# Register loads without bounds checks, waits counted from the data, and two chunks' sums on TensorE

## The chip, the cores and the metric

The kernel runs on one core of one Trainium2 chip. The metric is the device time of one execution in microseconds (us); lower is better. The engines of the core work side by side, each through its own instructions in order: PE (TensorE, matmuls), DVE (VectorE), ACT (ScalarE), POOL (GpSimd, here mostly the issuer of indirect transfers) and SP (SyncE, which only issues transfers and reads registers). They wait for each other on semaphores.

## The reference, cut to what matters

The input x is 8 x 4 batches of 128 tokens of 128 features. Each batch passes an attention block whose weights are modulated by a condition vector, then a feed-forward layer of eight experts. Each token goes to the two experts with the highest logits, and the two results are added.

```python
topk_vals, topk_idx = jax.lax.top_k(logits, TOP_K)          # TOP_K = 2
topk_w = jax.nn.softmax(topk_vals, axis=-1)
for e in range(E):                                          # E = 8
    cw = jnp.sum(topk_w * (topk_idx == e), axis=-1)
    y = jax.nn.gelu(x @ W1[e].T + b1[e], approximate=False) @ W2[e].T + b2[e]
    out = out + cw[:, None] * y
z = out + x
mu = jnp.mean(z, axis=-1, keepdims=True)
var = jnp.mean(jnp.square(z - mu), axis=-1, keepdims=True)
z = (z - mu) * jax.lax.rsqrt(var + LN_EPS) * ln_w + ln_b    # then added to the block's input
```

So the end of the computation is, for each token: expert result one + expert result two + the token itself, the mean and variance of that, the normalisation, and the addition of the input.

## The kernel before

The 32 batches are worked in C = 8 chunks of J = 4 batches (512 tokens). For each chunk, attention and the choice of experts run on PE, DVE and ACT. POOL then scatters the chunk's rows, two for each token, with indirect transfers (L317) into `xs` in device memory, where every expert has a region of its own. Tiles of 128 rows of one expert are the unit of expert work. Which tiles are full after a chunk depends on the data, so DVE writes lists of tiles (`list_slots`, L639) into `slot_tab`: for each slot a tile and its expert. There are K = 71 slots, more than there can be tiles. Slots 0 to 48 belong to the lists up to the seventh chunk; slots 49 to 56 and 57 to 70 belong to the last two lists, which both need the scatter of the last chunk.

For each slot, SP reads the tile's number into a register (L237), issues the load of the tile into `xg`, reads the expert's number (L239) and issues the load of that expert's first weights (`load_slot`, L230; the issues themselves stand at the helper's line L209). There are NX = 24 buffers for tiles. PE transposes the tile (`tokens_in`, L809, at the helper's line L744), reads the expert's number into a register of its own (L815), multiplies by the first weights (`up`, L825) and by the second (`down`, L839, with the bias at L841). ACT copies the transposed tile (L415), applies the activation (L423) and scales the result (L431). POOL scatters the 128 result rows back to token order into `yd` (L323). The order of slots is the same on all engines and written out by `places`.

A `value_load` with `min_val` and `max_val` reads a register and checks the value against the bounds when it runs.

The end: SP, having issued all 71 slots, waits until the slots that can hold a chunk's rows are in `yd`, and loads the chunk's rows, two for each token, into `yg` (`results_in`, L248). The limits of these waits are constants: slot 62 for chunks 0 to 6, slot 70 for chunk 7. DVE then does four chunks at a time: `total` (L667) adds the two results and the token and takes the statistics (L672, L673, L676, L679), and `inverse_deviations` (L682) works out the scale of 16 batches at once. ACT scales (`scale_results`, L490), DVE multiplies and adds the input (`finish`, L695), and SP stores. `shift_residual` (L660) is done by DVE before, while the last slots run. All of DVE's work is in program order: all totals of chunks 0 to 3, their deviations, totals of chunks 4 to 7, their deviations, eight finishes.

Of the kernel before, what the change touches and what calls it, by code (L numbers as in the profile page):

```python
# [18 lines left out]

def adaln_ffn(nc, x, xt, heads, small, w1s, w2t, norm, b2, out):  # L20


# [10 lines left out]
    N, B, F = x.shape  # L33
# [5 lines left out]
    J = 4  # L39
    C = B // J  # L40
    R = H // 2 + 1
    TOP = 2
# [10 lines left out]
    SCALE = 1.0 / math.sqrt(D)  # L53
    NOWHERE = 1.0

    def known(r):
# [26 lines left out]
    with ExitStack() as ctx:  # L83
# [61 lines left out]
        slotno = sb("slotno", [128, LISTS, 2])  # L145
        slot_tab = sb("slot_tab", [128, LISTS, 2], i32)
        W1B = FF + Q
        xg = sb("xg", [128, NX, W])
# [14 lines left out]
        def up_weights(n):  # L163
# [4 lines left out]
            return w1b[:, m % NB], m - NB  # L168

        spare = kT[:, :, :].rearrange("p j n -> p (j n)")  # L170
        stats = spare[:, 0:6 * B].rearrange("p (b k) -> p b k", k=6)
# [13 lines left out]
        def tiles(p):  # L185
            return p[:, :].rearrange("p (j n) -> p j n", j=J)

        names = ["heads_in", "small_in", "norm_in", "b2_in", "b2_kept", "b2_placed", "w2_in", "filled", "fill_set", "one_set",
                 "const0", "const1", "squared", "b2_split", "style_ps", "style_ready", "dsum_ps", "std_ready",
# [3 lines left out]
                 "slots_ready", "xg_ps", "xgT_ready", "h_ps", "h_ready", "y_ps", "y_ready",  # L193
                 "res_in", "x_shifted", "dev_ready", "scaled", "fin_ready", "out_done", "dve_chain"]
        s = {n: sem(n) for n in names}
# [9 lines left out]
        with nc.Block() as block:  # L205
            @block.sync
            def _(sp):
# [22 lines left out]
                def load_slot(n):  # L230
# [4 lines left out]
                    if n >= NX:  # L235
                        sp.wait_ge(y_out[(n - NX) % NY], 16 * ((n - NX) // NY + 1))
                    tile = sp.value_load(slot_tab[p:p + 1, r, 1:2], min_val=0, max_val=TILES - 1)  # L237
                    load(xg[:, n % NX], xs[bass.ds(tile * 128, 128), :], xg_in[n % NX])
                    expert = sp.value_load(slot_tab[p:p + 1, r, 0:1], min_val=0, max_val=E - 1)  # L239
                    weights, used = up_weights(n)  # L240
# [7 lines left out]
                def results_in(c):  # L248

                    if c == 0:  # L250
                        sp.wait_ge(s["o_ps"], J * (C + 1))
                    last = K if c == C - 1 else TOP * J * (C - 1) + E - 1
                    for u in range(NY):
                        sp.wait_ge(y_out[u], 16 * len(range(u, last, NY)))
                    rows = yd[c * 128 * J * TOP:(c + 1) * 128 * J * TOP, :]
                    load(yg[:, c], rows.rearrange("(p j t) f -> p j t f", j=J, t=TOP), y_in[c])
# [5 lines left out]
                for n in range(K):  # L262
                    load_slot(n)
                for c in range(C):
                    results_in(c)
# [7 lines left out]
            def _(pool):  # L273
# [13 lines left out]
                GP.iota(region[:, :], [[CAP * 128, E]], base=0, channel_multiplier=0, **exact)  # L287
                GP.iota(full[:, 0], [[CAP, E]], base=0, channel_multiplier=0)
                target = zrow[:, :, :, F].bitcast(i32).rearrange("p (c j) t -> p c j t", j=J)
                for c in range(C):  # L290
# [54 lines left out]
            def _(act):  # L345
# [144 lines left out]
                def scale_results(c):  # L490
                    act.wait_ge(s["dev_ready"], 1 + c // (C // 2))
                    for j in range(J):
                        b = c * J + j
                        last = A.activation(res[:, c, j], yg[:, c, j, 0], ACT.Identity, scale=y1[:, b], bias=nb[:, b])  # L494
                    last.then_inc(s["scaled"], 1)
# [5 lines left out]
            def _(dve):  # L501
# [137 lines left out]
                def list_slots(n):  # L639
# [18 lines left out]
                                    ).then_inc(s["slots_ready"], 1)  # L658

                def shift_residual(c):  # L660
                    if c == 0:
# [5 lines left out]
                def total(c):  # L667

                    b = c * J
                    dve.wait_ge(y_in[c], 16)  # L670
                    dve.wait_ge(s["z_ready"], c + 1)
                    link(V.tensor_tensor(out=yg[:, c, :, 0], in0=yg[:, c, :, 0], in1=yg[:, c, :, 1], op=ALU.add))  # L672
                    link(V.tensor_tensor(out=yg[:, c, :, 0], in0=yg[:, c, :, 0], in1=zrow[:, b:b + J, 0, 0:F],  # L673
                                         op=ALU.add))
                    for j in range(J):
                        last = V.bn_stats(out=stats[:, b + j], in_=yg[:, c, j, 0])  # L676
                    link(last)
                    for j in range(J):
                        last = V.bn_aggr(out=mv[:, b + j], in_=stats[:, b + j])  # L679
                    return last  # L680
# [52 lines left out]
                list_slots(C - 1)  # L733
                list_slots(C)
                for c in range(C):
                    shift_residual(c)
# [3 lines left out]
            def _(pe):  # L740
# [68 lines left out]
                def tokens_in(n):  # L809
# [4 lines left out]
                    transpose(pxg, xg[:, n % NX, 0:F]).then_inc(s["xg_ps"], 1)  # L814
                    expert_of[n] = pe.value_load(slot_tab[p:p + 1, c, 0:1], min_val=0, max_val=E - 1)  # L815

# [71 lines left out]
                places(C + 1, 0, LAST + 2 - (C + 1) * PLACES)  # L888


# [33 lines left out]
```

## Time and profile before

| what | us |
|---|---|
| time, median of 3 runs | 380.67 |
| lowest and highest | 379.96, 381.6 |
| profiled execution | 381.71 |
| its span, first to last instruction | 380.0 |
| PE busy | 263.6 (69%) |
| DVE busy | 272.3 (72%) |
| ACT busy | 221.4 (58%) |
| POOL busy | 171.3 (45%) |

The span is what the trace covers; the profiled execution took 1.71 us more than it. Busy shares are means over stages with different limits. The chain of waits follows the work that ended last back from the end, and at each step names the engine, queue or transfer that the next step waited for; "SPq" is the queue of SP's own instructions, "issue" is time for which the profile shows no cause.

### The profile page before, as it was taken

The page shows a single profiled execution, that of the slowest core. Times are in us where ns is not written, and L with a number is a line of the kernel's source. Part 1 is how long each engine was busy: PE and PEld are TensorE (multiplying, and loading weights), DVE is VectorE, ACT ScalarE, POOL GpSimd, SP SyncE. Part 2 cuts the span into 40 slices and gives each one's busy share as a digit, 9 for nine tenths or more (in the row PEclk, how much of TensorE's full clock was granted, in tenths as well). Part 3 has the DMA queues.
Part 4 walks back from the last instruction along what each step waited for, and adds up shares of the span by engine and source line. Part 5 has one row for each costly group of instructions (what it writes and reads, how often), then busy time and mean ns, then how long its engine had stood idle before and what let it go on. Part 6 is the DMA issues. An engine that isn't in the chain of part 4 may idle for free.

```text
span 380.0 us, 7562 instructions
## 1 busy us (share of the span) xinstructions
PE 263.6 (69%) x2022; PEld 235.0 (62%) x2022; DVE 272.3 (72%) x499; ACT 221.4 (58%) x649; POOL 171.3 (45%) x168
## 2 busy tenths in 40 slices
PE   4125724755759988988997997799787999891000
PEld 2005604645648986976995997698677888791000
DVE  3679999999999989988998995942900000019996
ACT  3342351454468599588689756748563676670632
POOL 6000008308408736855874872786773444443000
PEclk9999955866958999999999998999998999996555
DMA  6999994101156176136527515623755666686016
GB/s 239 405 420 415 412 423 191 43 35 37 54 149 170 44 181 167 48 88 165 128 64 169 155 50 121 170 74 93 186 147 141 172 167 167 158 265 257 31 34 187
DMA packets 35219, 62.90 MB, mean 166 GB/s; under 512 B 5389, under 2 KB 18911, under 8 KB 34923
## 3 DMA queue, kind: packets, MB, share of 16 engines
q1 hardware_dynamic: 29851, 52.11, 45.4%
q0 software_dynamic: 4320, 8.47, 6.3%
q10 hardware_dynamic: 1008, 1.84, 1.4%
q8 instruction: 19, 0.31, 0.4%
q14 instruction: 21, 0.17, 0.2%
HBM read 34.33 MB, written 28.52 MB: 165 GB/s over the span
## 4 chain that ended last, share of the span: by engine, by line
DVE 34%; PE 24%; issue 12%; SPq 10%; ACT 10%; DMA 5%; POOL 3%; ACTq 0%; POOLq 0%
DVE av L574 8%; PE pH L825 6%; DVE prod L538 5%; PE pY L839 5%; SPq L209 5%; DVE SF L540 4%; PE pO L771 4%; PE pZ L771 4%; SPq L237 3%; SPq L239 3%; DMA xg<-xs 2%; ACT h L423 2%; DVE kT L676 2%; POOL xs L317 2%; DVE av L673 1%
## 5 line engine op out<-in xcount | busy, mean ns | idle before, releaser
L317 POOL DMA_INDIRECT xs<-zrow,row_x x64 | 78.9, 1233 | 96.6 <-DVE zrow L605 78.0
L323 POOL DMA_INDIRECT yd<-yb,xg x71 | 86.6, 1220 | 77.1 <-ACT yb L431 53.8
L839 PE MATMUL pY<-w2T,h 128*128 x568 | 76.9, 279 | 6.6 <-ACT yb L431 4.4
L423 ACT ACTIVATE h<-pH,w1b 128x128 f32<-128x128 f32 x224 | 64.6, 380 | 23.6 <-PE pH L825 23.6
L839 PEld LDWEIGHTS pY<-w2T,h 128*128 128x128 f32 x568 | 70.6, 195 | 9.1 <-issue 9.1
L574 DVE TENSOR_TENSOR av<-pair 128x2048 f32<-128x2048 f32 x32 | 71.2, 2287 | 0.3
L825 PE MATMUL pH<-xgT,w1b 128*128 128x128 f32 x448 | 65.7, 293 | 7.2 <-issue 3.7
L825 PEld LDWEIGHTS pH<-xgT,w1b 128*128 128x128 f32 x448 | 58.5, 204 | 13.5 <-issue 10.9
L672 DVE TENSOR_TENSOR av<-av 128x512 f32<-128x512 f32 x8 | 5.3, 668 | 64.8 <-DMA av<-yd 64.6
L771 PE MATMUL pO<-ident,av 128*128 128x128 f32 x256 | 35.8, 301 | 8.5 <-DVE av L574 8.5
L538 DVE TENSOR_TENSOR prod<-pX,pair 128x4608 f32<-128x4608 f32 x8 | 39.6, 4952 | 2.8 <-ACT pair L376 2.8
L540 DVE TENSOR_REDUCE SF<-prod 128x576 f32<-128x4608 f32 x8 | 39.6, 4954 | 0.3
L771 PEld LDWEIGHTS pO<-ident,av 128*128 128x128 f32 x256 | 32.9, 157 | 9.8 <-issue 6.5
L771 PE MATMUL pZ<-ident,av 128*128 128x128 f32 x256 | 32.4, 282 | 0.0
L431 ACT ACTIVATE yb<-pY,xg 128x128 f32<-128x128 f32 x71 | 27.7, 390 | 4.9 <-PE pY L841 4.9
L771 PEld LDWEIGHTS pZ<-ident,av 128*128 128x128 f32 x256 | 30.3, 148 | 0.1
L744 PE MATMUL pG<-ident,xg 128*128 128x128 f32 x71 | 20.7, 292 | 10.9 <-DMA xg<-xs 7.3
L395 ACT ACTIVATE oT<-pO,style 128x128 f32<-128x128 f32 x16 | 5.9, 368 | 30.2 <-PE pO L771 30.2
L415 ACT COPY xgT<-pG 128x128 f32<-128x128 f32 x71 | 19.6, 276 | 5.3 <-PE pG L744 5.2
L494 ACT ACTIVATE av<-av,kT 128x128 f32<-128x128 f32 x32 | 12.5, 480 | 16.4 <-DVE kT L692 16.4
L754 PE MATMUL pX<-xT,small_sb 128*128 128x512 f32 x16 | 13.2, 923 | 11.4 <-DVE SF L540 11.2
L744 PEld LDWEIGHTS pG<-ident,xg 128*128 128x128 f32 x71 | 10.1, 142 | 17.6 <-DMA xg<-xs 9.3
(135 smaller groups left out, 364.9 us busy)
## 6 DMA issues: line engine op xcount, KB each, us to landing
xs<-fill SPq DMA_DIRECT2D x21, 780.0 KB, 13.2
w1b<-in_w1s_dram SPq DMA_DIRECT2D x56, 258.0 KB, 2.9
xg<-xs SPq DMA_DIRECT2D x71, 65.0 KB, 2.4
av<-yd SPq DMA_DIRECT2D x8, 512.0 KB, 6.9
prod<-in_w1s_dram SPq DMA_DIRECT2D x8, 258.0 KB, 2.8
w2T<-in_w2t_dram SPq DMA_DIRECT2D x1, 2048.0 KB, 24.9
xall<-in_x_dram SPq DMA_DIRECT2D x1, 2048.0 KB, 28.9
out_dram<-av SPq DMA_DIRECT2D x8, 256.0 KB, 2.2
```

The source lines that it names most:

```text
L317: GP.indirect_dma_start(xs, index, zrow[:, c * J + j, t, :], None).then_inc(scattered[c], 16)
L323: GP.indirect_dma_start(yd, index, yb[:, n % NY, :], None, bounds_check=C * 128 * J * TOP - 1, oob_is_err=False).then_inc(y_out[n % NY], 16)
L415: A.copy(xgT[:, n % 2], pxg).then_inc(s["xgT_ready"], 1)
L423: last = A.activation(h[:, n % 2, q], pH[n % 2][:, 128 * q:128 * q + 128], ACT.Gelu, bias=weights[:, FF + q:FF + q + 1])
L431: A.activation(yb[:, n % NY], py, ACT.Copy, scale=xg[:, n % NX, F + 1:F + 2]).then_inc(s["y_ready"], 1)
L538: link(V.tensor_tensor(out=prod[:, :, :, :], in0=tiles(pX).unsqueeze(2).broadcast_to([128, J, R, F]), in1=window(c % 2, 0, J, R), op=ALU.m ...
L540: V.tensor_reduce(out=SF[:, :, 0, :, 0:R].rearrange("p j h s -> p j s h"), in_=prod[:, :, :, :].rearrange("p j r (h d) -> p j r h d", d=D) ...
L574: V.tensor_tensor(out=av[:, j].rearrange("p s (h d) -> p s h d", d=D), in0=p, in1=v, op=ALU.mult).then_inc(s["av_ready"], 1)
L744: return PE.transpose(dst, src, ident[0:n, 0:n])
L771: last = PE.matmul(tiles(pOZ[j % 2])[:, j], av[:, j, d], ident[:, :], start=d == 0, stop=d == H - 1, is_transpose=True)
L825: last = PE.matmul(pH[u][:, 128 * q:128 * q + 128], weights[:, 128 * q:128 * q + 128], xgT[:, u], start=True, stop=True)
L839: PE.matmul(py, h[:, u, q], w[:, bass.ds(expert * (Q * F) + q * F, F)], start=q == 0, stop=False)
```

## The change

Three things are changed.

- The loads of tile and expert numbers on SP and PE lose their bounds, and with them the check.
- The limits of the waits in `results_in` are no longer constants. DVE works out (`count_needed`) for each chunk which slot is the last that holds a row of it, and from that the value that each of the four `y_out` semaphores has then. SP reads 16 such values into registers, four for each of chunks 3, 5, 6 and 7, after its last slot, and waits on them ahead of chunks 0, 4, 6 and 7. These 16 loads keep bounds. POOL writes one more small constant at the start.
- For chunks 6 and 7, PE adds the two results and the token in PSUM, with three matmuls by the identity (`sums`), after its last slot. DVE takes the statistics, and ACT the values to scale, from PSUM; the two additions of `total` fall away for these chunks.

```diff
+        turn_of = sb("turn_of", [128, NY])
+        last_row = sb("last_row", [128, C, E], i32)
+        last_tile = sb("last_tile", [128, C, E], i32)
+        needed = sb("needed", [128, C])
+        through = sb("through", [128, C, NY], i32)
+        rounds = sb("rounds", [128, C, NY], i32)
+        landed = sb("landed", [128, C, NY], i32)
...
+        left = SF[:, :, :, :, :].rearrange("p j a h s -> p (j a h s)")
+        holds = left[:, 0:C * LISTS * E].rearrange("p (c r e) -> p c r e", c=C, r=LISTS)
+        shift = left[:, 1024:1024 + LISTS * E].rearrange("p (r e) -> p r e", e=E)
+        slot_of = left[:, 1280:1280 + C * E].rearrange("p (c e) -> p c e", e=E)
...
+        summed = {C - 2: pX, C - 1: pO}
+
+        def whole(c):
+
+            return tiles(summed[c]) if c in summed else yg[:, c, :, 0]
...
-                    tile = sp.value_load(slot_tab[p:p + 1, r, 1:2], min_val=0, max_val=TILES - 1)
+                    tile = sp.value_load(slot_tab[p:p + 1, r, 1:2])
...
-                    expert = sp.value_load(slot_tab[p:p + 1, r, 0:1], min_val=0, max_val=E - 1)
+                    expert = sp.value_load(slot_tab[p:p + 1, r, 0:1])
...
-                    if c == 0:
-                        sp.wait_ge(s["o_ps"], J * (C + 1))
-                    last = K if c == C - 1 else TOP * J * (C - 1) + E - 1
                     for u in range(NY):
-                        sp.wait_ge(y_out[u], 16 * len(range(u, last, NY)))
+                        if c in until:
+                            sp.wait_ge(y_out[u], until[c][u])
...
                 for n in range(K):
                     load_slot(n)
+                sp.wait_ge(s["o_ps"], J * (C + 1))
+                sp.wait_ge(s["needs_ready"], 1)
+                until, done = {}, 0
+                for c in (C // 2 - 1, C - 3, C - 2, C - 1):
+                    until[done] = [sp.value_load(landed[0:1, c, u:u + 1], min_val=16,
+                                                 max_val=16 * len(range(u, K, NY))) for u in range(NY)]
+                    done = c + 1
                 for c in range(C):
                     results_in(c)
...
+                GP.iota(turn_of[:, :], [[-1, NY]], base=int(FAR) - OFFSET * CAP + NY - 1, channel_multiplier=0, **exact)
...
-                        last = A.activation(res[:, c, j], yg[:, c, j, 0], ACT.Identity, scale=y1[:, b], bias=nb[:, b])
+                        last = A.activation(res[:, c, j], whole(c)[:, j], ACT.Identity, scale=y1[:, b], bias=nb[:, b])
...
+                def count_needed():
+
+                    link(V.tensor_scalar(out=last_row[:, :, :], in0=base[:, :, :], scalar1=127.0, scalar2=None,
+                                         op0=ALU.add))
+                    link(V.tensor_scalar(out=last_tile[:, :, :], in0=last_row[:, :, :], scalar1=7, scalar2=None,
+                                         op0=ALU.logical_shift_right))
+                    link(V.tensor_tensor(out=shift[:, :, :], in0=first[:, 1:LISTS + 1], in1=full[:, 0:LISTS],
+                                         op=ALU.subtract))
+                    every = [128, C, LISTS, E]
+                    link(V.tensor_tensor(out=holds[:, :, :, :],
+                                         in0=full[:, 1:LISTS + 1].unsqueeze(1).broadcast_to(every),
+                                         in1=last_tile[:, :, :].unsqueeze(2).broadcast_to(every), op=ALU.is_ge))
+                    link(V.scalar_tensor_tensor(out=holds[:, :, :, :], in0=holds[:, :, :, :], scalar=-FAR,
+                                                in1=shift[:, :, :].unsqueeze(1).broadcast_to(every),
+                                                op0=ALU.mult, op1=ALU.add))
+                    link(V.tensor_reduce(out=slot_of[:, :, :], in_=holds[:, :, :, :].rearrange("p c r e -> p c e r"),
+                                         axis=AX.X, op=ALU.min))
...
+                    V.tensor_scalar(out=landed[:, :, :], in0=rounds[:, :, :], scalar1=16.0, scalar2=None, op0=ALU.mult
+                                    ).then_inc(s["needs_ready"], 1)
...
                 def total(c):
 
                     b = c * J
-                    dve.wait_ge(y_in[c], 16)
-                    dve.wait_ge(s["z_ready"], c + 1)
-                    link(V.tensor_tensor(out=yg[:, c, :, 0], in0=yg[:, c, :, 0], in1=yg[:, c, :, 1], op=ALU.add))
-                    link(V.tensor_tensor(out=yg[:, c, :, 0], in0=yg[:, c, :, 0], in1=zrow[:, b:b + J, 0, 0:F],
-                                         op=ALU.add))
-                    for j in range(J):
-                        last = V.bn_stats(out=stats[:, b + j], in_=yg[:, c, j, 0])
+                    if c in summed:
+                        dve.wait_ge(s["sum_ps"], 1 + list(summed).index(c))
+                    else:
+                        dve.wait_ge(y_in[c], 16)
+                        dve.wait_ge(s["z_ready"], c + 1)
...
+                    for j in range(J):
+                        last = V.bn_stats(out=stats[:, b + j], in_=whole(c)[:, j])
...
                 list_slots(C)
+                count_needed()
                 for c in range(C):
                     shift_residual(c)
...
-                    expert_of[n] = pe.value_load(slot_tab[p:p + 1, c, 0:1], min_val=0, max_val=E - 1)
+                    expert_of[n] = pe.value_load(slot_tab[p:p + 1, c, 0:1])
...
+                def sums(c):
+
+                    pe.wait_ge(y_in[c], 16)
+                    for n, part in enumerate((yg[:, c, :, 0], yg[:, c, :, 1], zrow[:, c * J:c * J + J, 0, 0:F])):
+                        last = PE.matmul(tiles(summed[c]), ident[:, :], part, start=n == 0, stop=n == 2)
+                    last.then_inc(s["sum_ps"], 1)
+
+                pe.wait_ge(s["s_ready"], C)
+                pe.wait_ge(s["z_ready"], C)
+                for c in summed:
+                    sums(c)
```

## Rows read from the trace of the kernel before

**Rows 1.** The page: the chain's shares by engine; granted TensorE clock in 40 slices.
```profile
PEclk9999955866958999999999998999998999996555
...
DVE 34%; PE 24%; issue 12%; SPq 10%; ACT 10%; DMA 5%; POOL 3%; ACTq 0%; POOLq 0%
```

**Rows 2.** The chain in order of time: start, duration (us), what.
```profile
200.60 0.47 issue
...
284.31 0.27 SPq L237
...
286.61 0.27 SPq L237
...
335.29 0.33 SPq L209
...
336.11 4.03 DMA av<-yd
```

**Rows 3.** SP by line: operation, count: duration ns min/median/max, first and last start.
```profile
L237 SPq TENSOR_LOAD <-slot_tab x71: 262/268/470, 71.9 to 333.4; - x71
L237 SPq FUSED_REGOPS  x71: 152/152/178, 72.4 to 333.7; - x71
L237 SPq SEQ_ASSERT  x71: 18/18/37, 72.6 to 333.9; - x71
...
L209 SPq FUSED_REGOPS  x142: 46/46/51, 72.7 to 335.1; - x142
```

**Rows 4.** Timeline of PE: start, duration, line, out<-in, [idle before <-releaser].
```profile
262.60 0.33 PE L744 MATMUL pG<-ident,xg 128*128 128x128 f32 x1
...
290.99 0.28 PE L744 MATMUL pG<-ident,xg 128*128 128x128 f32 x1
291.10 1.06 PE L825 MATMUL pH<-xgT,pair 128*128 128x128 f32 x8
...
292.94 0.28 PE L744 MATMUL pG<-ident,xg 128*128 128x128 f32 x1
...
316.26 0.33 PE L744 MATMUL pG<-ident,xg 128*128 128x128 f32 x1 [0.26 <-DMA xg<-xs]
...
317.02 1.13 PE L825 MATMUL pH<-xgT,prod 128*128 128x128 f32 x8 [0.43 <-ACT xgT L415]
```

**Rows 5.** Timeline of DVE in the last 40 us.
```profile
340.16 0.69 DVE L672 TENSOR_TENSOR av<-av 128x512 f32<-128x512 f32 x1 [64.55 <-DMA av<-yd]
...
358.82 0.66 DVE L672 TENSOR_TENSOR av<-av 128x512 f32<-128x512 f32 x1
...
360.24 0.87 DVE L676 BATCH_NORM_STATS2 kT<-av 128x6 f32<-128x128 f32 x4
...
376.60 0.69 DVE L701 TENSOR_TENSOR av<-av,xall 128x512 f32<-128x512 f32 x1
```

**Rows 6.** POOL's scatters (by line; one beside the shifts, timeline) and the shifts.
```profile
L317 POOL DMA_INDIRECT xs<-zrow,row_x x64: 954/963/2023, 56.3 to 281.9; - x64
...
273.14 1.50 POOL L317 DMA_INDIRECT xs<-zrow,row_x  x1 [0.30 <-issue]
...
L663 DVE TENSOR_TENSOR xall<-xall,norm_sb x8: 684/684/686, 270.7 to 274.9; 128x512 f32<-128x512 f32 x8
```

**Rows 7.** A matmul of 128x512: timeline at full clock, chain at low clock.
```profile
205.18 1.08 PE L754 MATMUL pX<-xT,small_sb 128*128 128x512 f32 x2
...
7.35 2.09 PE pX L754 x2
```

**Rows 8.** Groups by line and shape: busy us, mean ns of one.
```profile
L626 DVE TENSOR_SCALAR ended<-base 128x8 int32<-128x8 f32 x7 | 1.2, 165 | 0.0
...
L613 DVE TENSOR_TENSOR base<-pR,base 128x8 f32<-128x8 f32 x7 | 1.2, 165 | 9.3 <-PE pR L804 9.3
```

**Rows 9.** Transfers from 333 to 352 us: GB/s in 40 slices of 0.475 us.
```profile
GB/s 76 214 70 148 322 116 72 48 191 442 319 379 388 302 345 328 405 397 393 371 408 406 415 423 405 397 406 406 423 355 139 52 9 0 0 0 103 181 233 397
```

More of the change, by code:

```diff
@@ L54, in adaln_ffn @@
     NOWHERE = 1.0
+    FAR = 65536.0
     def known(r):
@@ L193, in adaln_ffn @@
                  "slots_ready", "xg_ps", "xgT_ready", "h_ps", "h_ready", "y_ps", "y_ready",
-                 "res_in", "x_shifted", "dev_ready", "scaled", "fin_ready", "out_done", "dve_chain"]
+                 "res_in", "x_shifted", "needs_ready", "dev_ready", "scaled", "sum_ps", "fin_ready", "out_done", "dve_chain"]
         s = {n: sem(n) for n in names}
@@ L658, in list_slots @@
                                     ).then_inc(s["slots_ready"], 1)
+                def count_needed():
[14 more added lines that the diff above has]
+                                         axis=AX.X, op=ALU.min))
+                    link(V.tensor_tensor(out=slot_of[:, :, :], in0=slot_of[:, :, :], in1=last_tile[:, :, :],
+                                         op=ALU.add))
+                    link(V.tensor_reduce(out=needed[:, :], in_=slot_of[:, :, :], axis=AX.X, op=ALU.max))
+                    link(V.tensor_tensor(out=through[:, :, :], in0=needed[:, :].unsqueeze(2).broadcast_to([128, C, NY]),
+                                         in1=turn_of[:, :].unsqueeze(1).broadcast_to([128, C, NY]), op=ALU.add))
+                    link(V.tensor_scalar(out=rounds[:, :, :], in0=through[:, :, :], scalar1=2, scalar2=None,
+                                         op0=ALU.logical_shift_right))
+                    V.tensor_scalar(out=landed[:, :, :], in0=rounds[:, :, :], scalar1=16.0, scalar2=None, op0=ALU.mult
+                                    ).then_inc(s["needs_ready"], 1)
                 def shift_residual(c):
@@ L669, in total @@
                     b = c * J
-                    dve.wait_ge(y_in[c], 16)
-                    dve.wait_ge(s["z_ready"], c + 1)
-                    link(V.tensor_tensor(out=yg[:, c, :, 0], in0=yg[:, c, :, 0], in1=yg[:, c, :, 1], op=ALU.add))
-                    link(V.tensor_tensor(out=yg[:, c, :, 0], in0=yg[:, c, :, 0], in1=zrow[:, b:b + J, 0, 0:F],
-                                         op=ALU.add))
+                    if c in summed:
[3 more added lines that the diff above has]
+                        dve.wait_ge(s["z_ready"], c + 1)
+                        link(V.tensor_tensor(out=yg[:, c, :, 0], in0=yg[:, c, :, 0], in1=yg[:, c, :, 1], op=ALU.add))
+                        link(V.tensor_tensor(out=yg[:, c, :, 0], in0=yg[:, c, :, 0], in1=zrow[:, b:b + J, 0, 0:F],
+                                             op=ALU.add))
                     for j in range(J):
-                        last = V.bn_stats(out=stats[:, b + j], in_=yg[:, c, j, 0])
+                        last = V.bn_stats(out=stats[:, b + j], in_=whole(c)[:, j])
                     link(last)
```

## The prediction

> **What bounds the kernel now.** I read the chain of waits first, because every engine is busy two thirds of the time and none is full. By engine the chain is split over DVE, PE, the SP queue and unexplained issue time [rows 1]. The change acts near the end, so I read the chain in order of time there. The last scatter of tokens has landed at 284.31 us. From there to 335.62 the chain is the SP queue alone, issuing two transfers for each of 22 slots (49 to 70, by the slot list in the code), 2.30 us a slot [rows 2]. Then comes the first load of summed-up rows from yd (336.11, landing 4.03 later), and from 340.16 DVE runs without a real gap to 377.29 [rows 2, 5]: eight totals, two blocks of inverse deviations, eight finishes. PE works beside it and isn't on this chain. So the end is: SP loop, then one landing (T0 = 340.16), then 37.1 us of DVE, then the last store. Whatever moves T0 or shortens DVE's totals moves the end one for one.
>
> **The change part by part.**
>
> *Unchecked loads on SP.* A checked load of a register is a TENSOR_LOAD of 0.268, a FUSED_REGOPS of 0.152 and a SEQ_ASSERT of 0.018; the address arithmetic (46 ns) is a row of its own at the DMA's line [rows 3]. I take it that the 0.152 and the 0.018 go, with the gaps of about 0.03 behind each: 0.23 a load. The bounds are 0.17 (the two durations alone) and 0.26. There are two loads a slot, so the pace goes from 2.30 to 1.84 us, and over 22 slots SP saves 44 x 0.23 = 10.1 us (7.5 to 11.4). Nothing stops SP from running ahead: its tile buffers go back 24 slots, its weight buffers are fresh or long read, and 322 KB per 1.84 us is 175 GB/s, while the eight yd loads later move about 400 GB/s [rows 9].
>
> *Unchecked loads on PE.* When PE waits for the next tile, it pays the load openly: the transpose starts at 316.26 and the next matmul at 317.02, 0.76 later, where 0.11 is enough when the load was done ahead (290.99 to 291.10) [rows 4]. Removing 0.2 of that counts only where PE is on the chain. In the middle of the run the chain passes such a gap once in each of three chunks (pieces like that of 200.60 [rows 2], the others 31 us apart before it): 0.6 us earlier. One more stands at the first slot of the list before the last (tile awaited, transpose at 262.60 [rows 4]): SP issues it 0.23 earlier and PE continues 0.2 sooner, and POOL's row of scatters that ends in 284.31 starts from that slot's result: 0.4. Bounds for the two together: 0 to 2.
>
> *Worked-out waits.* Before, chunks 0 to 6 wait for slots 0 to 62 and chunk 7 for all 71. I routed the reference's inputs with its own formulas: expert 5 gets 119 rows in all, less than one tile of 128, so its only tile stays open to the end and is slot 58. Chunks 0 to 4 therefore need slot 58, chunk 5 needs 59, chunk 6 needs 60 and chunk 7 needs 66 (67 to 70 are empty). The waits hardly loosen, and they weren't what held SP: before, it stood at the first load 0.49 after its last slot [rows 2]. At PE's unhindered pace of 1.95 us a slot [rows 4], slot 58 is out by about 313 and slot 66 by about 331, before SP arrives in either version. The gain from the waits is nothing for chunks 0 to 6; the last load follows the others at once instead of waiting for slot 70, and before nobody was late for it.
>
> *Their price.* The limits come from `landed`, and SP reads 16 of them, **checked** (these keep their bounds), after the last slot and ahead of the first yd load. This is serial: 16 x (0.268 + 0.152 + 0.018 + three gaps, in all 0.53) = 8.5 us (7.0 by durations alone, 9.6 at 0.60). Queued behind it are all eight yd loads, and DVE waits for the first. So the 10.1 that SP wins is nearly spent again: 1.6 is left.
>
> *count_needed on DVE.* Eleven operations ahead of the residual shifts, some 4 us (eight small ones at about 0.2 [rows 8], three over 576 elements at 0.76, by the shifts' 684 ns for 512 [rows 6]), where DVE has nothing else to do until T0. Its result is ready about 275, long before SP asks. But it runs while POOL issues the scatters on the chain. During the shifts (two inputs in SBUF, 270.71 to 275.6) a POOL issue takes 1.50 where the median is 0.963 [rows 6]. The shifts only move later within POOL's list; count_needed adds some 1.8 us of two-input operations that are not tiny, a third of the shifts, which lengthen two or three issues by 1.2 in all: 0.4 us, bounds 0 and 1.2. The Trainium skill says the same against this change: by SBUF — State Buffer, section "Who interferes with whom", a DVE instruction with two SBUF inputs contends with a GpSimd instruction that reads SBUF. That POOL's issue here lengthens by half agrees; the page calls such a block full, and by that the shift would be worth up to the 1.8 us of count_needed, 1.4 more than I take.
>
> *Sums on PE.* DVE's totals of chunks 6 and 7 lose both adds: from 358.82 to 360.24, 1.42 each [rows 5], together 2.84. bn_stats then reads PSUM. DVE operations of 128x8 take 165 ns from PSUM and from SBUF alike [rows 8], so I charge 0.1 for eight of them, with bounds 0 and 0.5. By the Trainium skill's VectorE: DVE Perf Modes, section "The TRN2 errata", a PSUM source costs VectorE 120 cycles against 58 at 0.96 GHz; by that it would be an estimated 0.5 us and the end 0.4 later than my sum. On PE a sum is three matmuls of 128x512 in two halves each: 1.08 us (0.91 pipelined) at full clock, 2.09 at the low one [rows 7]. PE has been idle for some 10 us then, and the clock falls to 0.5 after its work in the row of granted clock [rows 1], so I count the first sum at 2.09. The seventh load (chunk 6) lands about 8 us behind the first (six of 512 KB at 400 GB/s [rows 9]), near 346. At the low clock throughout, the sums end at 352.2 and 358.5; at the clock that comes back, about 353.5 for both. DVE asks at T0 + 18.66 and T0 + 19.9 [rows 5], 356.3 and 357.5. So they are hidden, at worst 1.0 short.
>
> *The iota on POOL at the start* is hidden: the chain there is input loads and PE.
>
> **The sum.** The last list starts at 284.31 - 0.6 - 0.4 + 0.4 = 283.7. SP's loop then takes 51.3 - 10.1, to 324.9; register loads, to 333.4; waits and issue as before, 0.5, to 333.9. Landing: the first took 4.03 with weight loads just ahead of it [rows 2]; now SP has issued nothing for 9 us, so I take 3.75 (bounds 3.3, which is 512 KB at 400 GB/s and some 2 us of way, and 4.03). T0 = 337.65, 2.5 earlier. DVE is 2.84 - 0.1 = 2.7 shorter. Together 5.2: the span goes from 380.0 to 374.8, the profiled execution from 381.71 (1.71 of it outside the span) to 376.5. That execution lies 1.04 above the median of the runs, so the median goes from 380.67 to 375.5.
>
> **The rivals.** (a) *Slower: the register loads eat more than the loop gives.* Place: SP between the last slot and the first yd load. If unbounded registers need more address arithmetic, or if the check was hidden under the DMA issue, a load saves s instead of 0.23. The end moves by 44 x (0.23 - s): it breaks even at s = 0.11, and at s = 0 T0 comes 7.6 us late and the time is 385.6. For it: the assert row alone is 18 ns, and only the FUSED_REGOPS has weight. Against it: loads, checks and issue stand strictly one after another on SP [rows 2, 3]. (b) *Nothing to measure:* one more operation and gap per DMA for the address, about 0.10, so s = 0.13: 44 x 0.10 = 4.4 back, 379.9. For it: one 46 ns operation per DMA is there now with known bounds. (c) *More:* PE's shorter load shows at two places in each of seven chunks, not at one in three: 14 x 0.23 = 3.2, less the 0.6 counted, so 372.9. For it: the chain spends 24% on PE [rows 1]; against it: between those places it runs through ACT and DVE, which don't change. (d) *The sums are late:* low clock (+1.0), PSUM reads (+0.4), landings a little later under load (+0.6): 377.5.
>
> **How the numbers follow.** Forecast 375.5 with chance 0.55, (c) 0.13, (d) 0.12, (b) 0.10, (a) 0.10. The forecast's own bounds, SP loop 7.5 to 11.4 and register loads 7.0 to 9.6, give about 3 us to either side. The range goes from 371.8 to 379.8; it leaves out (a) and most of (b). 0.5% is 1.9 us, about what a measurement of this kernel can tell from no change. Faster than 378.8: the forecast, (c) and (d), 0.78 after a little taken off for their tails; within 0.5%: 0.12, mostly (b); slower: 0.10, (a).
>
> **What would show it.** The pace of SP in the last list (1.84 us a slot) and no FUSED_REGOPS of 152 ns at the two loads; 16 checked loads of about 0.53 in a row between the last slot and the first yd load; T0 near 337.7 with DVE gapless behind it; no wait of DVE for the sums of chunks 6 and 7, whose totals take 1.2 instead of 2.62; POOL's scatters ending near 283. It is wrong if SP's pace stays above 2.1, if the 16 loads take under 6 or over 10 us, or if DVE stands before chunk 6.

## The result and the profile after

The change made the kernel slower: 396.18 us as the median of four runs (394.49 to 397.81), where the kernel before, on the same chip, took 380.31 (379.45 to 381.6). The ratio is 1.0414, with a 95% interval of 1.036 to 1.0468. The forecast was 375.5 with a range up to 379.8, so sign and range were both wrong. The profiled execution of after took 394.49 with a span of 392.8 us, against 381.71 and 380.0 before: 12.8 us more.

The page of after, with the granted clock and the chain's shares by engine:

```profile
PEclk9999955966859999999999999899999999999875
...
PE 52%; DVE 25%; issue 9%; ACT 9%; DMA 2%; POOL 2%; ACTq 0%; SPq 0%; POOLq 0%
```

PE has gone from 24% of the chain [rows 1] to 52%, and the SP queue from 10% to nothing. The clock is no reason there: it stands at its full level, 2.4 GHz, through the whole last list (granted clock 1.00 from 295 to 368 us). Next, PE's timeline in the last list (start, duration, line, what):

```profile
300.40 0.30 PE L801 MATMUL pG<-ident,xg 128*128 128x128 f32 x1
300.89 1.13 PE L882 MATMUL pH<-xgT,pair 128*128 128x128 f32 x8 [0.19 <-issue]
301.86 1.35 PE L896 MATMUL pY<-w2T,h 128*128 x8
303.15 0.23 PE L898 MATMUL pY<-b2p,ones_b 128*128 x1
303.28 0.30 PE L801 MATMUL pG<-ident,xg 128*128 128x128 f32 x1
```

From one slot's transpose to the next is 2.88 us now; before, with nothing to wait for, it was 1.95 [rows 4]. What releases the only gap in it is "issue": PE waited for no other engine and no transfer. The bare instructions of PE's queue tell what it did instead. Here are PE's queue rows of after by line (operation, count, duration in ns as min/median/max, first and last start); L872 is the register load, L896 and L898 the matmuls of `down` that use it:

```profile
L872 PEldq TENSOR_LOAD <-slot_tab x71: 296/305/492, 75.8 to 359.6; - x71
L896 PEldq FUSED_REGOPS  x568: 37/108/186, 86.9 to 367.8; - x190
L896 PEldq SEQ_ASSERT  x284: 18/18/24, 87.2 to 367.7; - x142
L898 PEldq FUSED_REGOPS  x142: 37/105/173, 88.8 to 368.2; - x142
L898 PEldq SEQ_ASSERT  x71: 18/18/18, 89.0 to 368.2; - x71
```

And the same lines of before, where they are L815, L839 and L841:

```profile
L815 PEldq TENSOR_LOAD <-slot_tab x71: 296/304/486, 76.1 to 336.9; - x71
L815 PEldq FUSED_REGOPS  x71: 146/151/165, 76.7 to 337.3; - x71
L815 PEldq SEQ_ASSERT  x71: 18/18/24, 76.9 to 337.5; - x71
L839 PEldq FUSED_REGOPS  x284: 46/46/51, 87.1 to 342.6; - x142
L841 PEldq FUSED_REGOPS  x71: 46/46/46, 87.6 to 342.8; - x71
```

The check at the load is gone (no FUSED_REGOPS and no SEQ_ASSERT at L872). But each slot has five addresses that depend on the expert's number, four of weights and one of the bias, and each of these has grown from one FUSED_REGOPS of 46 ns to two of 37 to 186 ns and an assert. One check a slot has become five: 71 asserts have become 355.

On SP the same edit did what was meant. SP's rows of after (L257 and L259 the two loads of a slot, L229 the address of the transfer, L286 the 16 reads of `landed`):

```profile
L257 SPq TENSOR_LOAD <-slot_tab x71: 262/266/472, 71.5 to 333.7; - x71
...
L259 SPq TENSOR_LOAD <-slot_tab x71: 262/272/492, 72.6 to 335.0; - x71
...
L229 SPq FUSED_REGOPS  x142: 46/46/55, 72.0 to 335.3; - x142
...
L286 SPq TENSOR_LOAD <-landed x16: 261/268/378, 335.9 to 344.5; - x16
L286 SPq FUSED_REGOPS  x16: 147/147/169, 336.2 to 344.9; - x16
L286 SPq SEQ_ASSERT  x16: 18/18/33, 336.4 to 345.1; - x16
```

There is no check at the loads and the address arithmetic is the one operation of 46 ns that it was before [rows 3]. The 16 reads stand behind the last slot, from 335.9 to 345.1. Last, the end, first in the chain (start, duration, what), then in DVE's timeline:

```profile
295.29 0.27 SPq L257
...
366.60 1.79 PE pY L896 x8
368.40 0.17 PE pY L898
368.57 4.45 PE pX L951 x6
373.01 2.59 PE pO L951 x6
```

```profile
348.90 0.69 DVE L728 TENSOR_TENSOR av<-av 128x512 f32<-128x512 f32 x1 [57.22 <-DMA av<-yd]
...
373.05 0.89 DVE L732 BATCH_NORM_STATS2 kT<-pX 128x6 f32<-128x128 f32 x4 [5.76 <-PE pX L951]
...
375.63 0.89 DVE L732 BATCH_NORM_STATS2 kT<-pO 128x6 f32<-128x128 f32 x4 [1.27 <-PE pO L951]
```

The last list starts at 295.29, where it started at 284.31 [rows 2]; PE finishes its slots at 368.57 and only then sums chunks 6 and 7, and DVE waits 5.76 and 1.27 us for the two sums. The first sum takes 4.45 us and the second 2.59: from 368.6 to 371 the granted clock is 0.50 (1.2 GHz), after PE had stood 0.95 us ahead of its last slot, and it is back at 1.00 for the second. So about 1.9 of the 5.76 us are the clock's; the rest is the late end of the slots. In us against before: list start +10.98; SP's loop of 22 slots, to the end of its last transfer's issue, 40.48 in place of 51.31, so -10.83; reads and the way to the first load +9.06; landing -0.47; so T0, the start of DVE's totals, is 8.74 later. From there DVE's totals are shorter by 2.8 and its waits longer by 7.0. That is +12.9, against the span's +12.8. T0 isn't on the chain of after, though: DVE's wait of 5.76 for the first sum means that T0 could have come that much later and the end would have been the same.

### The profile page after: what moved, and what is told of

It is laid out like the page before. It is cut to its first block, busy times and chain, and to the rows that moved or that the text cites. A ratio compares the mean times of both kernels' runs of the same rounds, so it can differ in the third digit from the quotient of the medians.

```text
span 392.8 us, 7918 instructions
## 1 busy us (share of the span) xinstructions
PE 301.3 (77%) x2034; PEld 249.2 (63%) x2034; DVE 275.0 (70%) x506; ACT 225.1 (57%) x649; POOL 171.0 (44%) x169
## 3 DMA queue, kind: packets, MB, share of 16 engines
q10 hardware_dynamic: 1008, 1.84, 1.4%
## 4 chain that ended last, share of the span: by engine, by line
PE 52%; DVE 25%; issue 9%; ACT 9%; DMA 2%; POOL 2%; ACTq 0%; SPq 0%; POOLq 0%
PE pY L896 18%; PE pH L882 14%; DVE av L600 7%; DVE prod L564 5%; PE pZ L828 4%; PE pO L828 4%; DVE SF L566 4%; PE pG L801 2%; PE pY L898 2%; DVE av L754 1%; ACT pair L416 1%; ACT L449 1%; ACT L416 1%; PE pR L845 1%; PE pZ L836 1%
## 5 line engine op out<-in xcount | busy, mean ns | idle before, releaser
L349 POOL DMA_INDIRECT yd<-yb,xg x71 | 85.7, 1207 | 102.7 <-ACT yb L457 79.3
L896 PE MATMUL pY<-w2T,h 128*128 x568 | 97.8, 299 | 9.6 <-ACT yb L457 6.0
L896 PEld LDWEIGHTS pY<-w2T,h 128*128 128x128 f32 x568 | 78.6, 192 | 25.1 <-issue 15.4
L882 PEld LDWEIGHTS pH<-xgT,w1b 128*128 128x128 f32 x448 | 57.5, 201 | 12.9 <-issue 12.9
L728 DVE TENSOR_TENSOR av<-av 128x512 f32<-128x512 f32 x6 | 4.0, 669 | 57.2 <-DMA av<-yd 57.2
L457 ACT ACTIVATE yb<-pY,xg 128x128 f32<-128x128 f32 x71 | 26.8, 377 | 25.6 <-PE pY L898 25.6
L811 PE MATMUL pX<-xT,small_sb 128*128 128x512 f32 x16 | 13.3, 926 | 11.4 <-DVE SF L566 11.2
L441 ACT COPY xgT<-pG 128x128 f32<-128x128 f32 x71 | 18.8, 265 | 0.1
L898 PE MATMUL pY<-b2p,ones_b 128*128 x71 | 16.1, 227 | 0.2
L380 ACT ACTIVATE zT<-pZ,small_sb,demod 128x128 f32<-128x128 f32 x32 | 12.0, 456 | 6.0 <-PE pZ L836 6.0
```

What stands on the lines that cost most here:

```text
L349: GP.indirect_dma_start(yd, index, yb[:, n % NY, :], None, bounds_check=C * 128 * J * TOP - 1, oob_is_err=False).then_inc(y_out[n % NY], 16)
L457: A.activation(yb[:, n % NY], py, ACT.Copy, scale=xg[:, n % NX, F + 1:F + 2]).then_inc(s["y_ready"], 1)
L882: last = PE.matmul(pH[u][:, 128 * q:128 * q + 128], weights[:, 128 * q:128 * q + 128], xgT[:, u], start=True, stop=True)
L896: PE.matmul(py, h[:, u, q], w[:, bass.ds(expert * (Q * F) + q * F, F)], start=q == 0, stop=False)
L898: PE.matmul(py, ones_b[:, :], bias[:, bass.ds(expert * F, F)], start=False, stop=True).then_inc(s["y_ps"], 1)
```

## The experiments

**Theory A:** the register without bounds makes PE check at every use, and that alone makes the change slower; the other parts do what was forecast. **The rivals:** the 16 reads and the later first load take the time, with PE's rows a side effect off the chain; SP's unbounded addresses cost; the sums on PE or `count_needed` cost. The first four runs separate these, the others measure the remaining parts one by one. All ratios are to before, with their 95% interval.

**e1: after, with PE's bounds put back.**

```diff
-  expert_of[n] = pe.value_load(slot_tab[p:p + 1, c, 0:1])
+  expert_of[n] = pe.value_load(slot_tab[p:p + 1, c, 0:1], min_val=0, max_val=E - 1)
```

> The change, with the bounds on PE's load of the expert's number put back; all else as changed. Theory A (without bounds on the register, every one of PE's five dynamic addresses in a slot gets arithmetic and a check of its own, and PE's slots take 2.9 us instead of 2.0): the last list starts near 284, SP's loop takes 40, T0 is near 338 and the sums of chunks 6 and 7 are ready in time: span 374 to 376, time 375 to 377. Rival B (the 16 register loads and the counted waits on SP are what costs): no gain from this, still 390 or more. Rival C (count_needed beside POOL's scatters, or the faster issue of SP against PE's weights): the last list still starts 6 or more us later than before, 382 to 390.

Measured: 375.44 us (374.15 to 376.62), ratio 0.9844 [0.9798, 0.989]. One line takes 20.7 us off after's median (22.0 when each is taken against the before that was measured with it, 380.31 and 381.6), and what is left looks like the forecast's 375.5. That the two agree to 0.1 is in part luck: the gain on its own before is 6.2 us, where the forecast had 5.2. The forecast's steps appear one by one in the chain (list start, last slot's second transfer, first read, first yd load, T0):

```profile
282.35 0.27 SPq L257
...
322.14 0.33 SPq L229
...
322.58 0.27 SPq L286
...
332.04 3.76 DMA av<-yd
335.83 0.70 DVE av L728
```

SP takes 40.1 us for 22 slots (1.82 a slot), the reads and the way to the load 9.6, the landing 3.76. PE now waits 6.5 us for the yd load before its first sum, in place of DVE waiting for PE.

**e2: before, with only PE's bounds dropped.**

```diff
-  expert_of[n] = pe.value_load(slot_tab[p:p + 1, c, 0:1], min_val=0, max_val=E - 1)
+  expert_of[n] = pe.value_load(slot_tab[p:p + 1, c, 0:1])
```

> The kernel before, with only the bounds on PE's load dropped. Theory A: PE's down matmuls get five checks a slot for one; the last list starts near 295, the slots of the last list take 2.9 us on PE, SP's loop at 2.30 us is then the shorter one; chunk 7 waits for slot 70 (about 372) and its load, and the end is 392 to 396. Rivals B and C: none of their causes is in this kernel, so 379 to 381, or a little less because a check on PE is gone.

Measured: 397.88 us (396.11 to 398.44), ratio 1.0406 [1.0359, 1.0454]. This one edit reproduces the whole loss, without unchecked loads on SP, reads or sums. Its rows on PE's queue are those of after:

```profile
L839 PEldq FUSED_REGOPS  x568: 37/108/186, 86.9 to 369.9; - x190
...
L839 PEldq SEQ_ASSERT  x284: 18/18/24, 87.1 to 369.8; - x142
```

Theory A holds, and the rivals that put the loss elsewhere fall. The last list starts at 296.61 here, some 12 us later than before, and the last load of summed-up rows leaves SP when the last slot's result has landed (374.42), so PE's lateness reaches the end by another way than in after, where it came through the sums.

**e3: before, with only SP's two loads unchecked.**

```diff
-  tile = sp.value_load(slot_tab[p:p + 1, r, 1:2], min_val=0, max_val=TILES - 1)
+  tile = sp.value_load(slot_tab[p:p + 1, r, 1:2])
...
-  expert = sp.value_load(slot_tab[p:p + 1, r, 0:1], min_val=0, max_val=E - 1)
+  expert = sp.value_load(slot_tab[p:p + 1, r, 0:1])
```

> The kernel before, with only the bounds of SP's two loads dropped; waits are the old constants, PE as before. By the pace read after the change (1.80 us a slot instead of 2.30) SP's loop ends 11 us earlier, the constants (slot 62) are met by then or shortly after, and T0 moves to 329 to 331: time 369 to 371 (theory A and rival B alike). Rival C, as far as it is SP's faster issue that slows PE: PE's slots stay at 2.3 us or more and the time is 375 or more.

Measured: 371.45 us (371.28 to 373.85), ratio 0.9748 [0.9697, 0.9799]: 10.15 us won, where the prediction had 10.1 for SP's loop. What is next late appears in the chain: the result that the first load waits for, slot 62's, lands, and only then does SP issue:

```profile
323.03 3.21 DMA yd<-yb,xg
...
326.39 3.65 DMA av<-yd
330.06 0.70 DVE av L672
```

SP stands 3.9 us before this wait: the constant waits, which held nobody before, do hold SP once it is quicker. So the agreement with 10.1 is not as close as it looks. In the two profiles T0 is 10.1 earlier, and that is 2.2 of an earlier list (282.14 against 284.31), 11.1 of the loop (282.14 to 322.35, by SP's last transfer), 3.6 given back to waits and way, and 0.4 of a quicker landing.

**e4: after, with the bounds declared for PE but not checked in the run.**

```diff
-  expert_of[n] = pe.value_load(slot_tab[p:p + 1, c, 0:1])
+  expert_of[n] = nc.s_assert_within(pe.value_load(slot_tab[p:p + 1, c, 0:1]), 0, E - 1,
+                                    skip_runtime_bounds_check_because="a counted list entry")
```

> The change, with PE's load still unchecked, but its value declared to lie between 0 and 7 without a check at run time, so that the five addresses need none. Theory A: one operation for an address as before and no check at the load: as with bounds put back, or up to 1.5 us less where PE waited for the check, 373.5 to 376.5. Rival B: 390 or more. Rival C: 382 to 390.

Measured: 372.45 us (370.94 to 373.35), ratio 0.9742 [0.9697, 0.9787]. The load is the same as in after; only what the compiler knows of the value differs, and that is worth 23.7 us (25.0 with each against its own before). PE's queue has neither the check at the load nor the asserts at the uses, and PE's slots are back at 1.96 us:

```profile
L897 PEldq FUSED_REGOPS  x284: 46/46/46, 87.4 to 332.4; - x142
```

```profile
295.95 0.28 PE L801 MATMUL pG<-ident,xg 128*128 128x128 f32 x1
296.07 1.06 PE L883 MATMUL pH<-xgT,pair 128*128 128x128 f32 x8
...
297.91 0.28 PE L801 MATMUL pG<-ident,xg 128*128 128x128 f32 x1
...
342.68 3.75 PE L952 MATMUL pX<-av,ident 128*128 128x512 f32 x4 [9.35 <-DMA av<-yd]
```

With after, e4 tells where the time goes. PE's slots end at 333.3 here and at 368.6 in after, 35.3 later: 14.6 by the start of the last list (280.73 against 295.29), the rest in the list itself, 22 slots of about 1 us more. Of these 35.3, 9.35 are used up by PE's wait for the load and 5.7 by the time for which the first sum lay ready before DVE asked for it (347.6 to 353.32); that sum is 0.4 quicker in after, and the wait for the second adds 1.3. That leaves 21.2, which is what the spans differ by.

**e5: e4, with the 16 reads moved ahead of slot 49.** If the reads cost what was forecast, they should be nearly free where SP waits for the last scatter anyway.

```diff
+  if n == LATE:
+      sp.wait_ge(s["needs_ready"], 1)
+      until, done = {}, 0
+      for c in (C // 2 - 1, C - 3, C - 2, C - 1):
+          until[done] = [sp.value_load(landed[0:1, c, u:u + 1], ...) for u in range(NY)]
   load_slot(n)
...
-  sp.wait_ge(s["needs_ready"], 1)
-  until, done = {}, 0
...
```

> As the kernel with PE's value declared (372.45), but SP reads the 16 limits ahead of slot 49, where it waits for the last scatter anyway, instead of after slot 70. If the 16 reads cost what the trace after shows (9.5 us from SP's last slot to the first yd load, about 9 of it the reads) and lie on the path, T0 moves from 335.0 to 326 and the time to 363 to 365. Rival: something else, the result of slot 58 or the landing of the loads, is late next, and less than 5 us are won (368 or more).

Measured: 366.67 us (365.21 to 367.64), ratio 0.9591 [0.9534, 0.9647]. 5.8 us better than e4, not the 9 of the reads. The chain (first read, last read, first slot, last slot, first yd load) shows why:

```profile
273.65 0.27 SPq L285
...
282.40 0.15 SPq L285
282.73 0.26 SPq L257
...
324.65 0.33 SPq L229
...
325.17 4.07 DMA av<-yd
```

SP waits 3.6 us for `landed`, begins to read at 273.65, and is still reading when the last scatter lands; the list starts at 282.73 in place of 280.73 and its last transfer goes out 3.25 later than in e4, of which 2.0 is that start. So of the 9.3 us that fall away between the last transfer and the first load 3.25 are lost again, 0.3 more by a longer landing, and T0 is 5.8 earlier. The reads themselves account for little of this. Where they don't stand ahead of the list, it starts 2.3 to 2.4 us after POOL begins the last scatter (278.36 and 280.73 in e4); here it is 3.2 (279.52 and 282.73), and in e8, where SP waits only 0.8 us for `landed`, 3.2 too (276.79 and 280.01). So about 0.8 us of the 16 reads shows in either kernel. The other 1.2 of the later start is a later scatter, no more than that start differs from profile to profile, and the 1.25 that SP's loop takes longer isn't traced.

**e6: before, with the counted waits alone (the reads at the end).** `count_needed`, the reads and the waits as in the change; checked loads on both engines and DVE's totals as before.

```diff
-  last = K if c == C - 1 else TOP * J * (C - 1) + E - 1
-  sp.wait_ge(y_out[u], 16 * len(range(u, last, NY)))
+  if c in until:
+      sp.wait_ge(y_out[u], until[c][u])
...
+  until[done] = [sp.value_load(landed[0:1, c, u:u + 1], min_val=16, ...) for u in range(NY)]
...
+  count_needed()
```

> The kernel before with the counted waits alone (count_needed, 16 checked reads after slot 70); loads checked as before, no sums on PE. The reads put 9 us between the last slot and the first yd load: T0 near 349, time 389 to 391. If count_needed also slows POOL's scatters, the last list starts after 284.3 by up to 1.2 us. Rival (the reads hide behind results that are late anyway): 380 to 383.

Measured: 388.59 us (388.4 to 389.2), ratio 1.0182 [1.0126, 1.0239]: 7.6 us lost. In the chain the reads stand alone between the last slot and the first load:

```profile
281.78 0.26 SPq L257
...
333.89 0.33 SPq L229
334.33 0.28 SPq L286
...
343.68 3.58 DMA av<-yd
```

From the last slot's issue to the first load is 9.5 us, where it was 0.49 before, and no shorter wait pays for it. In the profiles T0 is 7.1 later and not 9.0, because the list starts 2.5 earlier here and the landing is 0.5 shorter, while SP's loop takes 1.1 longer. The list starts no later than in the kernels without `count_needed` (284.31 before, 282.05 in e7), so that part's price doesn't appear.

**e7: before, with the sums of chunks 6 and 7 on PE alone.**

```diff
+  summed = {C - 2: pX, C - 1: pO}
...
+  for n, part in enumerate((yg[:, c, :, 0], yg[:, c, :, 1], zrow[:, c * J:c * J + J, 0, 0:F])):
+      last = PE.matmul(tiles(summed[c]), ident[:, :], part, start=n == 0, stop=n == 2)
```

> The kernel before with the sums of chunks 6 and 7 on PE alone; constant waits and checked loads as before. Two totals lose 1.42 us each and DVE finds the sums ready: 2.7 less, 377.5 to 379. Rival (the sums are late, because the last load waits for slot 70 and lands near 353, and PE's clock is low): DVE stands before chunk 7 and the time is 380 to 382.

Measured: 378.58 us (377.03 to 380.05), ratio 0.9927 [0.9898, 0.9956]: 2.4 us won, where the prediction had 2.7. DVE's totals of chunks 5, 6 and 7:

```profile
355.82 0.87 DVE L728 BATCH_NORM_STATS2 kT<-av 128x6 f32<-128x128 f32 x4
...
357.02 0.86 DVE L728 BATCH_NORM_STATS2 kT<-pX 128x6 f32<-128x128 f32 x4
...
358.21 0.86 DVE L728 BATCH_NORM_STATS2 kT<-pO 128x6 f32<-128x128 f32 x4
```

The totals are 1.2 us apart where both adds are gone, without a wait. From PSUM four of these operations take 0.86, from SBUF 0.87: the charge for reading PSUM is nothing. The sums are done at 354.4, 2.6 us before DVE asks for the first.

**e8: e5, with four sums on PE.** With PE's slots ended near 333, PE is free when DVE's totals begin.

```diff
-  summed = {C - 2: pX, C - 1: pO}
+  summed = {C - 4: pX, C - 3: pO, C - 2: pZ, C - 1: pR}
...
+  pe.wait_ge(s["placed"], C)
```

> As the kernel with hoisted reads, with the sums of chunks 4 to 7 on PE instead of 6 and 7 (two more banks). If PE ends its slots near 332 and a sum takes 2.8 us at full clock, all four are ready when DVE asks (from T0 + 13.4, about 339.5): 2.8 us less than with two, 360 to 362. Rival: PE is late with the first of them and DVE waits, no gain over two sums (363 to 365).

Measured: 363.22 us (362.68 to 364.53), ratio 0.9523 [0.9467, 0.958]: 3.5 us better than e5, where two more totals without adds are worth 2.84. (In the profiles the difference is 4.8: T0 is 3.3 earlier in e8, mostly by the start of the list, which follows an earlier last scatter and not the sums, the totals are 2.84 shorter, and a wait of 1.27 is new.) PE starts its sums right behind its last slot, and DVE waits only for the last of the four:

```profile
333.40 1.94 PE L953 MATMUL pX<-av,ident 128*128 128x512 f32 x4
...
343.96 0.89 DVE L733 BATCH_NORM_STATS2 kT<-pR 128x6 f32<-128x128 f32 x4 [1.27 <-PE pR L953]
```

PE's slots, four sums of 2.6 us and DVE's tail are now one chain: PE is the bound.

**e9: e8, with eight reads in place of sixteen** (one limit for chunks 0 to 6, one for chunk 7).

```diff
-  for c in (C // 2 - 1, C - 3, C - 2, C - 1):
+  for c in (C - 2, C - 1):
```

> As the kernel with hoisted reads and four sums (363.22), with 8 reads instead of 16: chunks 0 to 6 share the limit of chunk 6 (slot 60 for 58 and 59, two slots more). In the traces with hoisted reads the 16 end at 282.7 and 280.0, at or after the landing of the last scatter; with 8 they end 4.4 us earlier and are hidden. The last list then starts 0 to 2 us earlier, but PE's sums, on which DVE already waits 1.3 us, become the limit: 361 to 363.5.

Measured: 362.0 us (361.69 to 365.05), ratio 0.9486 [0.9458, 0.9514]. The lowest time of the study, but 1.2 from e8 with ranges that overlap; that fewer reads make the kernel faster isn't shown. In its profile they are wholly hidden: the list starts 2.4 us after POOL begins the last scatter (278.98 and 281.34), as without reads.

**e10: e8, with the constant waits of before, no reads and no `count_needed`.** Are the worked-out waits worth something once SP is quick?

```diff
-  until[done] = [sp.value_load(landed[0:1, c, u:u + 1], ...) for u in range(NY)]
+  until = {c: [16 * len(range(u, K if c == C - 1 else TOP * J * (C - 1) + E - 1, NY)) for u in range(NY)]
+           for c in range(C)}
...
-  count_needed()
```

> As the kernel with hoisted reads and four sums, but with the constant waits of before (slot 62, slot 70) and no count_needed: what the counted waits are worth once SP is fast and their reads are hidden. With SP's unchecked loads alone, SP stood 3.9 us at slot 62 and T0 was 330.1, against 325.9 with counted waits; so 365 to 367. Rival (the waits are worth nothing, as I reckoned for the change): 361 to 364.

Measured: 363.39 us (361.6 to 363.58), ratio 0.9509 [0.9473, 0.9546]. The same as e8 and e9. SP waits 0.9 us for slot 62, T0 is 327.26 in place of 325.94 (the list starts 1.2 later in this profile), and DVE's wait for PE's last sum shrinks from 1.27 to 0.71: part of what SP loses before the first load, DVE would have waited for PE anyway. Counting, reading and waiting to a worked-out number bring nothing that was measured in any kernel of this study.

## Why the prediction was wrong, step by step

**The step that failed is "Unchecked loads on PE".** It counted what goes at the load, 0.2 us at a few places, and took everything else as unchanged. What the runs showed in its place is 71 checks removed and 355 added, PE's slot 1 us longer, +16.3 us by itself (e2 against before), -20.7 and -23.7 when it is undone within after (e1, e4). The mechanism stood in the text, in rival (a): "If unbounded registers need more address arithmetic". But it was placed on SP, because the rows that were read for it were SP's: (a) let it eat up at most the whole gain of SP's loop, 385.6 us with a chance of 0.10, and (b) priced it at one more operation per transfer, 379.9 with 0.10. PE's rows of address arithmetic (L839 and L841 in the trace of before, above) were in no group: they show that five addresses a slot depend on the same register, on an engine whose slot of 1.95 us was already longer than the 1.84 to which SP was to be sped up. Reading the list of a register's uses, engine by engine, would have put rival (a) on PE. With the prediction's own 0.23 us for a check, five new ones less the one at the load come to an estimated 0.92 us a slot; the slot grew by 0.93 (1.95 to 2.88).

**It failed a second time through that:** "PE works beside it and isn't on this chain" held only while its slot took 1.95 us. At 2.9 the row of scatters that opens the last list comes 11 us later and the slots end at 368.6, where the prediction had PE idle for some 10 us and starting the first sum near 346.

**Right, by e1 and the parts alone:**

- *SP's loop.* Predicted 1.84 us a slot and 10.1 us; measured 1.84 in after, 1.82 in e1, and 10.15 us in e3, with the reservation made there.
- *The reads.* Predicted 8.5 (7.0 to 9.6) and 0.5 to the load; measured 9.6 in e1 and in after from the last slot to the load. Put at the end, they cost 7.6 us (e6) and take back most of SP's gain, as predicted.
- *The worked-out waits win nothing.* e10 and e8 are the same. The reason given, that nobody was late for the constant waits, is half right: in e3 the quicker SP does wait 3.9 us for slot 62, in e10, with PE relieved of its check, 0.9. PE's slots take 1.96 us each in e4, without the check, and 1.96 and about 2.3 by turns in e3, with it.
- *T0.* Predicted 337.65 with the last list at 283.7. e1 has 335.83 with the list at 282.35. The start of the list differs by some 2 us from profile to profile (284.31 before; 282.05 in e7 and 281.78 in e6, with PE's loads as before), so 1.35 of this says nothing on the change. The landing was 3.76, predicted 3.75.
- *The sums.* Predicted -2.7 and hidden at 353.5; e7 gave -2.4, done at 354.4 and unawaited. PSUM as a source cost nothing, where 0.1 was charged. The 0.5 us that the prediction estimated from the Trainium skill (VectorE: DVE Perf Modes, section "The TRN2 errata") isn't seen: 0.86 from PSUM against 0.87 from SBUF for four.

**The other rivals.** (c) priced a real removal of PE's check at 3.2 us less than no removal. e4 against e1 is such a removal and gave 3.0 (the runs' ranges don't overlap), not the forecast's 1.0; where it lies isn't traced: the two profiled executions differ by only 0.8, and the list's start, 1.6 earlier in e4, differs by as much between profiles anyway. (d), late sums, came true in after by 5.76 and 1.27 us, mostly for a reason that (d) didn't name: PE's slots ended late. The low clock that (d) did name gave about 1.9 of it, the loads nothing. (b) didn't occur. *count_needed's* 0.4 couldn't be seen: POOL's scatters beside DVE's work take up to 1.49 us in after and 1.46 in e1, no more than the 1.50 of before [rows 6], and the list starts no later with `count_needed` (282.35 in e1, 281.78 in e6) than without. So what the Trainium skill says of two-input DVE work and GpSimd (SBUF — State Buffer, section "Who interferes with whom") has no visible price here beyond the lengthened issues that [rows 6] shows without the change.

**The parts add up roughly.** Alone they are -10.15 (e3), +7.6 (e6) and -2.4 (e7), together -4.95; e1, which has all three, gave -6.2. With PE's +16.3 (e2) the sum is +11.4; after gave +15.9. The remainder of 4.5 fits the way the parts meet: SP's gain is worth nothing while PE bounds the list, and the sums now stand behind PE's last slot. That split of the remainder was not measured by a run of its own.

## What to carry to other kernels

Dropping a register's bounds needn't drop its check: on SP the check went, on PE it moved to every address that uses the register. Count the uses, engine by engine, before leaving bounds out, and where the value is known to be in range, declare the bounds without a check in the run (e4) in place of leaving them unstated. Serial register reads belong where their queue waits anyway, and only as far as their values are ready by then (e5, e8); a wait worked out at run time has to win more than its reads cost, and here it never did (e6, e10).

## What the runs showed of the hardware that was not expected

- One register without bounds cost PE two FUSED_REGOPS (37 to 186 ns each) and a SEQ_ASSERT (18 ns) at each address in SBUF, where a bounded one costs one of 46 ns; with five such addresses, a slot went from 1.96 to about 2.9 us. On SP, the same edit on addresses of transfers in device memory added nothing (46 ns before and after). Whether the engine or the memory makes this difference was not separated.
- PE's sequencer can hold matmuls back with its own arithmetic: eight matmuls that take 0.89 us in the chain of e4 take 1.18 to 1.35 in most slots of after's last list, at the same clock, with no other engine to wait for.
- Reading PSUM in place of SBUF made no difference to DVE's statistics of 128x128 (0.86 against 0.87 us for four).
